# Scores per chunk, full-size decay transposes, one gate step less and a new instruction order in a gated delta rule kernel

## The edit

Four things are changed. `b_score` on TensorE is split, so that each chunk's product is a call of its own that waits for that chunk alone; VectorE reads the four together as before. The transposes that turn the row of decays into columns (`a_D`) go from 64 by 64 to 128 by 128. In `c_keep` the sum of two gates and the addition of 1e-6 become one instruction. And the lists of all five engines are reordered; the amount of work in them stays the same apart from the first three.

```diff
 # VectorE
-                dve.tensor_scalar(neg_decay[:, r, :], banks[n][0][:, 0:NC * H].rearrange("p (c k) -> p c k", c=NC)[:, :, 0], -1.0, None,
+                dve.tensor_scalar(neg_decay[:, r, :], banks[n][0][:, :].rearrange("p (c k) -> p c k", c=NC)[:, :, 0], -1.0, None,
                                   ALU.mult).then_inc(S.dcol_ready, 1)
...
-                dve.wait_ge(S.score_ps[m], u + m)
+                dve.wait_ge(S.score_ps[m], NC * (u + m))
...
-                step(4, dve.tensor_tensor(kept_sum[:, 0, :], kept_pick[:, 0, :], kept_pick[:, 1, :], ALU.add))
-                step(5, dve.tensor_scalar(kept_sum[:, 1, :], kept_sum[:, 0, :], 1e-6, None, ALU.add))
-                step(6, dve.reciprocal(kept_sum[:, 2, :], kept_sum[:, 1, :]))
+                step(4, dve.scalar_tensor_tensor(kept_sum[:, 0, :], kept_pick[:, 0, :], 1e-6, kept_pick[:, 1, :], ALU.add, ALU.add))
+                step(5, dve.reciprocal(kept_sum[:, 2, :], kept_sum[:, 0, :]))
 # TensorE
-                    last = nc.tensor.transpose(banks[n][0][:, c * H:(c + 1) * H], decay_row[0:H, c * P:(c + 1) * P], eye[0:H, 0, 0:H])
+                    last = nc.tensor.transpose(banks[n][0][:, c * P:(c + 1) * P], ch(decay_row, c), eye[:, 0, :])
...
-            def b_score(b):
+            def b_score(b, c):
                 n, u, m, r = b
-                pe.wait_ge(S.og_ready[m], NC * (u + 1))
-                for c in range(NC):
-                    last = mm(psB1[m][:, 3 * P + c * E:3 * P + (c + 1) * E], og[m][:, c, :], score_w[:, :])
-                last.then_inc(S.score_ps[m], 1)
+                pe.wait_ge(S.og_ready[m], NC * u + c + 1)
+                mm(psB1[m][:, 3 * P + c * E:3 * P + (c + 1) * E], og[m][:, c, :], score_w[:, :]).then_inc(S.score_ps[m], 1)
```

The lists where they matter most, at the start and at the end:

```diff
 # SyncE
-            x_load(3); x_load(2); x_load(4); x_load(5); l_out(0); l_in(0); t_out(0); t_in(0); l_out(1); l_in(1)
+            x_load(2); x_load(3); x_load(5); l_out(0); x_load(4); l_in(0); t_out(0); t_in(0); l_out(1); l_in(1)
 # VectorE, start
-            a_norm(slot[0]); a_norm(slot[1]); router_prep(); a_xnT_lo(slot[0]); a_kv(slot[0], 0); a_kv(slot[0], 1)
-            a_kv(slot[0], 2); a_kv(slot[0], 3); a_xnT_lo(slot[1]); score_consts(); a_betak(slot[0])
-            a_kv(slot[1], 0); a_kv(slot[1], 1); a_norm(slot[2]); a_kv(slot[1], 2); a_kv(slot[1], 3); a_norm(slot[3])
+            a_norm(slot[0]); a_norm(slot[1]); a_xnT_lo(slot[0]); a_kv(slot[0], 0); a_kv(slot[0], 1)
+            a_kv(slot[0], 2); a_xnT_lo(slot[1]); router_prep(); a_norm(slot[2]); a_kv(slot[0], 3); a_kv(slot[1], 0)
+            a_kv(slot[1], 1); a_betak(slot[0]); a_kv(slot[1], 2); a_kv(slot[1], 3); a_norm(slot[3]); score_consts()
 # TensorE, start
-            router_mm(); a_T(slot[0]); score_mm(); a_kv(slot[0], 0); a_kv(slot[0], 1); a_T(slot[1])
-            a_kv(slot[0], 2); a_kv(slot[0], 3); a_g(slot[0]); a_kv(slot[1], 0); a_kv(slot[1], 1); a_q(slot[0])
-            a_kv(slot[1], 2); a_kv(slot[1], 3); a_R(slot[0]); a_g(slot[1]); a_kT(slot[0]); a_q(slot[1])
+            router_mm(); a_T(slot[0]); a_kv(slot[0], 0); a_kv(slot[0], 1); a_T(slot[1]); a_kv(slot[0], 2)
+            a_kv(slot[0], 3); a_g(slot[0]); a_kv(slot[1], 0); a_kv(slot[1], 1); score_mm(); a_kv(slot[1], 2)
+            a_kv(slot[1], 3); a_q(slot[0]); a_q(slot[1]); a_g(slot[1]); a_R(slot[0]); a_R(slot[1]); a_kT(slot[0])
 # TensorE, end
-            b_w(slot[7], 3); b_w(slot[6], 3); b_qw(slot[7], 3); b_qw(slot[6], 3); b_o(slot[7], 3); b_o(slot[6], 3)
-            b_score(slot[7]); b_score(slot[6]); c_cum()
+            b_o(slot[7], 2); b_w(slot[6], 3); b_score(slot[7], 2); b_w(slot[7], 3); b_qw(slot[6], 3)
+            b_qw(slot[7], 3); b_o(slot[6], 3); b_o(slot[7], 3); b_score(slot[7], 3); b_score(slot[6], 2)
+            b_score(slot[6], 3); c_cum()
```

More of the change, by code:

```diff
@@ new lines, in _ @@
+            a_values(slot[0]); a_qa(slot[0]); i_far(0, 1); a_qa(slot[1]); a_score_x(slot[1]); a_values(slot[1])
+            a_score_x(slot[2]); a_score_x(slot[3]); a_inject(slot[2]); a_inject(slot[3]); i_far(0, 0); a_qa(slot[2])
+            a_rstd_pow(slot[4]); a_rstd_pow(slot[5]); a_kend(slot[0]); a_kend(slot[1]); i_far(1, 0)
+            a_values(slot[2]); a_inject(slot[4]); a_qa(slot[3]); a_values(slot[3]); a_values(slot[4])
+            a_kend(slot[2]); i_far(1, 1); a_qa(slot[4]); a_rstd_pow(slot[6]); a_rstd_pow(slot[7]); w_down_rest()
@@ new lines, in _ @@
+            a_inject(slot[5]); a_qa(slot[5]); a_score_x(slot[4]); a_kend(slot[3]); i_far(2, 0); i_far(2, 1)
+            a_inject(slot[6]); a_qa(slot[6]); a_values(slot[5]); a_values(slot[6]); a_inject(slot[7])
+            a_kend(slot[4]); a_qa(slot[7]); i_far(3, 0); i_far(3, 1); c_bias(); c_rstd_pow(); h_lo(0)
+            a_kend(slot[5]); h_lo(1); a_values(slot[7]); a_score_x(slot[5]); a_score_x(slot[6]); a_score_x(slot[7])
+            a_kend(slot[6]); f_pick(0); f_pick(1); a_kend(slot[7]); f_pick(2); f_pick(3)
@@ new lines, in _ @@
+            a_xn(slot[5]); i_T32(0, 0); i_Xd(0, 0); i_X32(0, 0); a_kss(slot[4], 0); i_Z64(0, 0); i_T32(0, 1)
+            i_T64(0, 0); i_X32(0, 1); i_X64(0, 0); w_copy(slot[0], 0); i_Xd(0, 1); a_kss(slot[4], 1)
+            a_kss(slot[4], 2); a_kss(slot[4], 3); a_acol(slot[4]); i_Z64(0, 1); a_q(slot[4]); i_T64(0, 1)
+            wT_copy(slot[0], 0); a_beta(slot[4]); i_X64(0, 1); a_g(slot[4]); w_copy(slot[1], 0); w_copy(slot[0], 1)
+            wT_copy(slot[0], 1); wT_copy(slot[1], 0); i_Mt(1, 0); w_copy(slot[1], 1); w_copy(slot[0], 2)
@@ new lines, in _ @@
+            wT_copy(slot[0], 2); a_kT(slot[4]); w_down_cut(); i_Xd(1, 0); wT_copy(slot[1], 1); i_T32(1, 0)
+            i_X32(1, 0); i_Mt(1, 1); i_Z64(1, 0); wT_copy(slot[0], 3); a_xnT(slot[5]); i_T64(1, 0)
+            w_copy(slot[1], 2); i_X64(1, 0); wT_copy(slot[1], 2); w_copy(slot[2], 0); wT_copy(slot[2], 0)
+            a_kss(slot[5], 0); a_kss(slot[5], 1); a_kss(slot[5], 2); a_beta(slot[5]); a_kss(slot[5], 3)
+            a_acol(slot[5]); late_consts(); a_g(slot[5]); a_q(slot[5]); a_kT(slot[5]); a_xn(slot[6])
@@ new lines, in _ @@
+            w_copy(slot[2], 1); i_T32(1, 1); wT_copy(slot[1], 3); wT_copy(slot[2], 1); a_xnT(slot[6]); i_X32(1, 1)
+            i_Xd(1, 1); i_Z64(1, 1); a_kss(slot[6], 0); a_kss(slot[6], 1); i_T64(1, 1); i_X64(1, 1)
+            w_copy(slot[3], 0); a_kss(slot[6], 2); w_copy(slot[2], 2); wT_copy(slot[3], 0); a_beta(slot[6])
+            wT_copy(slot[2], 2); a_kss(slot[6], 3); a_acol(slot[6]); a_g(slot[6]); a_q(slot[6]); a_kT(slot[6])
+            a_xn(slot[7]); wT_copy(slot[2], 3); i_Mt(2, 1); i_Mt(2, 0); w_copy(slot[3], 1); wT_copy(slot[3], 1)
@@ new lines, in _ @@
+            a_xnT(slot[7]); a_kss(slot[7], 0); a_kss(slot[7], 1); a_kss(slot[7], 2); a_beta(slot[7])
+            a_acol(slot[7]); a_kss(slot[7], 3); a_g(slot[7]); a_q(slot[7]); a_kT(slot[7]); i_Xd(2, 0); i_T32(2, 0)
+            i_X32(2, 0); i_Z64(2, 0); i_T32(2, 1); w_copy(slot[3], 2); wT_copy(slot[3], 2); i_T64(2, 0); i_X64(2, 0)
+            w_copy(slot[4], 0); c_xnT(); i_X32(2, 1); i_Xd(2, 1); i_Z64(2, 1); c_soft(); wT_copy(slot[4], 0)
+            c_sigh(0); i_T64(2, 1); c_sigh(1); h_hi(0); wT_copy(slot[3], 3); w_copy(slot[4], 1); i_X64(2, 1)
@@ new lines, in _ @@
+            w_copy(slot[5], 0); i_Mt(3, 1); i_Mt(3, 0); wT_copy(slot[4], 1); wT_copy(slot[5], 0); h_hi(1)
+            w_copy(slot[5], 1); w_copy(slot[4], 2); wT_copy(slot[4], 2); wT_copy(slot[5], 1); i_Xd(3, 1)
+            f_out(0, 0); f_out(0, 1); wT_copy(slot[4], 3); w_copy(slot[5], 2); f_out(1, 0); i_T32(3, 1)
+            wT_copy(slot[5], 2); i_X32(3, 1); i_Z64(3, 1); f_out(1, 1); i_T64(3, 1); i_T32(3, 0); f_out(2, 0)
+            f_out(2, 1); wT_copy(slot[5], 3); i_X64(3, 1); w_copy(slot[7], 0); wT_copy(slot[7], 0); i_Xd(3, 0)
@@ L740, in _ @@
+            i_X32(3, 0); i_Z64(3, 0); i_T64(3, 0); i_X64(3, 0); w_copy(slot[7], 1); w_copy(slot[6], 0); f_out(3, 0)
+            wT_copy(slot[6], 0); f_out(3, 1); wT_copy(slot[7], 1); w_copy(slot[6], 1); wT_copy(slot[6], 1)
+            w_copy(slot[7], 2); wT_copy(slot[7], 2); w_copy(slot[6], 2); wT_copy(slot[6], 2); wT_copy(slot[6], 3)
+            wT_copy(slot[7], 3)
         @engines.vector
@@ L1126, in _ @@
-            a_dcol(slot[0]); a_xnT_lo(slot[2]); a_row(slot[1]); a_kv(slot[2], 0); a_kv(slot[2], 1)
-            a_xnT_lo(slot[3]); a_kv(slot[2], 2); a_kv(slot[2], 3); a_kv(slot[3], 0); a_kv(slot[3], 1)
-            a_kv(slot[3], 2); a_kv(slot[3], 3); solve(0); a_betak(slot[2]); a_row(slot[2]); a_dcol(slot[1])
-            a_gamT(slot[2]); a_betak(slot[3]); a_norm(slot[4]); a_norm(slot[5]); a_row(slot[3]); i_X8(0)
-            a_U(slot[2]); a_gamT(slot[3]); a_U(slot[3]); a_dcol(slot[2]); i_Y(0, 0, 0); a_dcol(slot[3])
@@ new lines, in _ @@
+            a_betak(slot[1]); a_gamT(slot[0]); a_row(slot[0]); a_gamT(slot[1]); a_U(slot[0]); a_U(slot[1])
+            a_xnT_lo(slot[2]); a_dcol(slot[0]); a_row(slot[1]); a_kv(slot[2], 0); a_kv(slot[2], 1)
```

(91 more changed lines are left out.)

161 lines of the change are left out of this document (19 added, 142 removed).

## The program it belongs to

```python
# attention, on the layer-normed x; k is normed, alpha, beta and gate are sigmoids
S = S @ (a_t * (I - b_t * k_t k_t^T)) + b_t * v_t k_t^T
o = (q_t @ S) * g_t
x = x + (o @ Wo + bo)
# experts, on the layer-normed x
gates = softmax(xf @ w_router.T);  topk_gates, topk_idx = top_k(gates, 2)
capacity = ceil(N / 8 * 1.25)                    # N = 8 * 512 tokens
keep = position_in_expert < capacity             # cumsum over all tokens before
topk_gates = topk_gates * keep / (sum(topk_gates * keep) + 1e-6)
y = sum_e combine_e * (silu(xf @ w_gate.T) @ w_down[e].T);  x = x + y
```

## The kernel as it stood

| what | value |
|---|---|
| time before, median of 2 runs | 237.47 us (235.86 to 239.09) |
| the profiled execution's own time | 236.37 us |
| its span on the slowest core | 234.2 us |
| spans of the 8 cores | 228.1 to 234.2 us |
| PE busy (matmul) | 199.1 us, 85% |
| DVE busy | 147.6 us, 63% |
| ACT busy | 102.9 us, 44% |
| POOL busy | 101.7 us, 43% |

### One profiled run, no edit

How to read it: one execution, slowest core, us unless ns; L and a number is a source line. 1 busy time by engine, 2 the same in 40 slices (tenths; PEclk the granted TensorE clock), 3 DMA queues, 4 the chain that set the end, 5 groups by cost and what they waited for, 6 DMA issues and landing times.

```text
span 234.2 us, 4785 instructions; the slowest of 8 cores (228.1 to 234.2 us)
## 1 busy us (share of the span) xinstructions
PE 199.1 (85%) x1569; PEld 172.7 (74%) x1569; DVE 147.6 (63%) x552; ACT 102.9 (44%) x319; POOL 101.7 (43%) x141
## 2 busy tenths in 40 slices
PE   7169397846989999999998999899999999999810
PEld 3068386646977998899888998777998888787710
DVE  2325589599272388468676477752763576897575
ACT  1445394711966715556463463613344336242000
POOL 0391299079440059957012629100078778233000
PEclk9956979995995999999999999656999999799955
DMA  4773013120123200001302001112000000000001
GB/s 114 148 248 99 11 49 69 6 36 15 28 52 61 34 3 1 0 3 18 58 8 48 0 1 27 6 10 43 0 4 0 4 0 0 3 0 1 3 0 45
DMA packets 29721, 7.35 MB, mean 31 GB/s; under 512 B 23008, under 2 KB 29280, under 8 KB 29664
## 3 DMA queue, kind: packets, MB, share of 16 engines
q1 hardware_dynamic: 28688, 6.56, 13.4%
q10 hardware_dynamic: 1008, 0.47, 0.9%
HBM read 6.11 MB, written 1.18 MB: 31 GB/s over the span
## 4 chain that ended last, share of the span: by engine, by line
PE 61%; DVE 14%; DMA 10%; SPq 7%; issue 4%; ACT 3%; DVEq 0%; ACTq 0%
PE psB L1183 21%; PE psI L1183 19%; PE psA L1183 7%; PE psK L1183 6%; DMA t_image<-in_zeros 3%; DMA xin<-in_x_slots 2%; SPq L268 2%; PE psB L1366 2%; ACT Xf L562 2%; DMA l_image<-U 1%; DMA Z8f<-t_image 1%; PE psK L1250 1%; PE psI L1319 1%; DVE store L789 1%; DVE a_st L754 1%
## 5 line engine op out<-in xcount | busy, mean ns | idle before, releaser
L411 POOL TENSOR_TENSOR inject<-eye,beta_k 128x512 f32<-128x512 f32 x8 | 8.3, 1039 | 44.7 <-DVE beta_k L821 44.7
L539 ACT ACTIVATE wT<-psB 128x128 f32<-128x128 f32 x32 | 8.8, 275 | 22.1 <-PE psB L1366 12.8
L1183 PE MATMUL psI<-Xc,far 128*128 128x128 f32 x128 | 17.2, 279 | 0.2 <-DVE Xc L874 0.2
L1183 PEld LDWEIGHTS psI<-Xc,far 128*128 128x128 f32 x128 | 15.5, 192 | 0.8 <-DVE Xc L874 0.6
L1183 PE MATMUL psI<-Z8f,far 128*128 128x128 f32 x64 | 9.9, 315 | 4.8 <-DMA Z8f<-t_image 4.2
L622 ACT ACTIVATE store<-store 128x128 f32<-128x128 f32 x32 | 9.7, 305 | 9.5 <-DVE store L780 9.3
L918 DVE TENSOR_TENSOR og<-psB,store 128x128 f32<-128x128 f32 x28 | 7.9, 289 | 9.4 <-PE psB L1183 9.0
L532 ACT ACTIVATE w_sb<-psB 128x128 f32<-128x128 f32 x24 | 6.4, 275 | 17.0 <-PE psB L1183 16.9
L599 ACT ACTIVATE xn<-xin,a_nmr,a_rstd 128x128 f32<-128x128 f32 x32 | 13.1, 483 | 0.5 <-PE psA L1200 0.3
L1183 PEld LDWEIGHTS psI<-Z8f,far 128*128 128x128 f32 x64 | 9.2, 227 | 5.1 <-DMA Z8f<-t_image 4.3
L754 DVE BATCH_NORM_STATS2 a_st<-xin 128x6 f32<-128x128 f32 x32 | 6.9, 278 | 9.5 <-DMA xin<-in_x_slots 9.5
(11 more groups left out here) (254 smaller groups left out, 621.5 us busy)
## 6 DMA issues: line engine op xcount, KB each, us to landing
xin<-in_x_slots SPq DMA_DIRECT2D x9, 256.0 KB, 3.2
own_space<-in_w_down_T SPq DMA_DIRECT2D x2, 512.0 KB, 7.9
l_image<-U SPq DMA_DIRECT2D x16, 32.0 KB, 1.7
Z8c<-t_image SPq DMA_DIRECT2D x4, 128.0 KB, 2.5
Z8f<-t_image SPq DMA_DIRECT2D x16, 32.0 KB, 2.3
eye<-in_eye ACTq DMA_DIRECT2D x1, 256.0 KB, 5.2
t_image<-in_zeros SPq DMA_DIRECT2D x2, 128.0 KB, 6.9
block<-l_image SPq DMA_DIRECT2D x16, 8.0 KB, 2.0
```

Of the source, the lines that this page charges most:

```text
L411: pool.tensor_tensor(inject[:, :, :], eye[:, :, :], beta_k[m][:, :].unsqueeze(2).to_broadcast([P, NC, P]), ALU.mult).then_inc(S.inject_rea ...
L539: act.activation(wT[m][:, :], psB1[m][:, 0:P], ACT.Copy).then_inc(S.wT_ready[m], 1)
L1183: return nc.tensor.matmul(o, lhsT, r, start=start, stop=stop)
```

## A guess before measuring

TensorE was taken to set the pace from 60 to 215 us, transfers and VectorE's list at the start, a VectorE chain at the end. 0.9 + 0.2 + 0.3 + 0.3 - 1.0 gained 0.7: 236.8 us, 80% between 233.3 and 240.0.

## Measured

New time over old: 0.959, so faster.

| what | before | after |
|---|---|---|
| median of all executions | 236.14 us (10) | 229.22 us (11) |
| ratio of the two | 1 | 0.959, interval 0.951 to 0.967 |
| median span of the 8 cores | 230.7 us | 221.5 us |
| mean granted TensorE clock, by core | 0.881 to 0.916 | 0.931 to 0.960 |
| time at half clock, mean of a core | 50.0 us | 24.9 us |

The kernel is 4.1% faster by the ratio. Single cores are used only for what they show of a mechanism.

A forecast was written before the change was run, and what follows sets the result against it.

The forecast's parts named there:

- the term for the reordered middle: Middle of the kernel, lists reordered while TensorE is busy: little idle time to recover, 0.3 us of gain booked.
- The start: Start: input issued first lands about 2 us sooner, more work ahead of the first solve nearly cancels it; 0.3 us gain.
- The tail: End: five of eight score products leave the chain, 1.2 us, and go to places ahead; net gain 0.9 us.
- The gate step: End chain: the gate step that goes was 0.18 us with 0.02 of issue; 0.2 us less.
- The wide transposes: TensorE, each of 8 slots: four transposes take 0.60 instead of 0.47 us; 1.0 us lost in all.
- The way it was thought to go wrong: First solve starts 2 us later, new order adds some 3 us of stalls in the middle: 242.5 us; slower by over 2%: 0.08.

## Review

### Why the prediction was wrong

The prediction was 236.8 us, within 2%, and the kernel became 4.1% faster (ratio 0.959, 0.951 to 0.967). The main cause is TensorE's clock. TensorE was at half clock (1.2 instead of 2.4 GHz) for 50.0 us of a core's time before and for 24.9 us after, at the same 27.4 us without a product in flight up to its last one. The step that failed is the term for the reordered middle: it was said to have little idle time to recover, and 0.3 us was booked. The idle time was indeed small, and there was no less of it after (3.6 us before, 4.5 us after, from the first product with a solve's blocks to the end of the solves), but the clock stood nowhere in the sum: in that middle TensorE was at half clock for 26 us before and for 4 us after, which the profile shows as busy. From that first product to the last score product the way went from 167.9 to 159.1 us, 8.8 us less; at the 0.4 us for each us at half clock that the next point works out, the 22 us less at half clock come to about as much (an estimate).

- **What half clock costs.** With 20 products that compute nothing put into the old order at the third solve, 4.3 us of work, no core fell there any more, and the kernel took as long as before (0.9973, 0.9922 to 1.0023). The stretch from the third to the fourth solve went from 39.9 to 38.1 us in spite of the added work; less that work it is 33.8 us, or 34.5 us with the 0.7 us of waits that the work covered, and the new order takes 34.3 us. (A stretch runs on TensorE from the first product with one solve's blocks to the first with the next one's.) So of the 5.6 us gained there 5.4 are the clock's, about 0.4 us for each of the 13.7 us at half clock.
- **What holds the clock.** The order, not the small edits: with the wide transposes and the shorter gate step alone, the old order kept its half clock (52.8 us on the mean core) and its time (1.0011). In the new order the solve's 32 by 32 products alternate with full-size ones. Undone in the one stretch of the third solve, the clock fell on all cores and the ratio to the kernel before rose from 0.959 to 0.991. The small products then stood together and 1.5 us of waits between them was no longer covered; which of the two brings the fall is open. In the old order three of eight cores fell within 0.3 us of the start of the long wait there, so a long wait is not needed for it. Putting the score products of each slot together again cost 1.0 us at the end and brought half clock back near 190 us on five cores (ratio 0.985).
- **The start.** The prediction let an input that lands sooner and more work ahead of the first solve nearly cancel, 0.3 us of gain: the first solve's product comes 0.6 us sooner, but the old start gave medians of 50.2 to 52.5 us in five profiled executions, so 0.6 us can't be told from none. Missed was what follows: before, TensorE waited 3.2 to 4.2 us for the first solve's blocks, and on seven of eight cores the clock fell from 2.6 us ahead of the next product to 1.1 us after it, 2.80 us on one core for sixteen records that take 1.95 us at full clock. The new order has no such wait. Filling the wait alone gave 0.6% (0.9941), and the stretch behind it 2.1 us. The Trainium skill, "TensorE: Matmul & The Clock Gate", section "HAM oscillation — how this bites in real kernels", describes such a case, a wait for a transfer after which the next group of products starts at the lower rate; the trace agrees on five cores, where the fall came ahead of the group, and on four of them the sixteen records took 3.8 us. Its next section, "A second HAM failure mode: psum-queue depth-cycling", tells of a kernel in which frequent short idle times between groups made the clock swing; ahead of the fall near 148 us there are holes of 0.27 and 0.92 us, but on three cores the fall came within 0.3 us of the longer one's start, so here short holes are not shown to be the cause.
- **The tail.** The prediction took five products off the end, 1.2 us, and 0.9 net: right in kind and nearly in size. They were worth 1.0 us when put back. The way from the last solve to the last score went from 18.5 to 16.2 us, but the other 1.3 us are no gain: six records of the experts' products (1.5 us) now stand ahead of the last solve's end and not behind it. With the stretch before it the way took 56.2 us before and 55.9 us after.
- **The gate step.** 0.2 us forecast, 11.1 to 10.9 us measured behind the last score product, and 10.9 us too with the two small parts alone.
- **The wide transposes.** Four took 0.60 us after 0.47 us, as forecast. The 1.0 us in all could not be seen: both small parts together moved the time by 0.1%, with an interval from -0.3% to +0.5%.
- **The way it was thought to go wrong**, some 3 us of stalls added to the middle, came about only in small part (0.9 us more without a product in flight), but it is real: moving a few calls of TensorE's list alone tore holes of over 2 us and cost 1.4% (0.1 to 2.6%).

### What to carry to other kernels

Read the granted clock beside the busy share before saying that a busy engine has nothing to give: 26 us at half clock in the middle decided more here than the waits did. Try small and narrow products between full-size ones, where they also cover the waits between the small groups, and test what a fall costs by filling its place with products that compute nothing: if the stretch gets no longer by them, the clock is the price. A fall taken away can come back later, so look at the whole clock line again (with the first wait filled the stretch behind it gained 2.1 us, and the way behind the fourth solve's product took 2.4 us more in the same execution), and move calls in all engines' lists together. Count the work between two landmarks before a shorter stretch is called a gain.

### What the runs showed of the hardware that was not expected

- A product of 8 columns costs as much as one of 128 when such products stand in a block: sixteen records of 128x8 took 1.92 us before, 0.24 us a product of two records, a block of eight records 0.89 us, and two records of 128x128 follow each other every 0.22 to 0.24 us. Alone between other products it is cheaper: in the kernel after the next product started 0.14 us behind it (median of 60 places at full clock without a wait).
- The clock had only two values in these traces, 1.0 and 0.5, with all eight cores busy.
- The length of a fall is not fixed by the program: the same list gave 10.2 us at half clock on three cores and 13.7 us on five in one execution, and the stretch took 38.8 and 39.8 to 40.3 us there. With eight filler products it gave none on one core and 10.2 to 13.7 us on seven.
